# Filling the row of constants in KU on ScalarE instead of GpSimd, and an earlier place for one square root

### What does this kernel compute?

```python
def _L0_xattn_ref(x, latents, ln_m_g, ln_m_b, ln_l_g, ln_l_b, Wq, Wkv, Wout):
    x = layer_norm(x, ln_m_g, ln_m_b)          # the context, 4096 x 256
    lat = layer_norm(latents, ln_l_g, ln_l_b)  # 256 x 256
    q = lat @ Wq
    kv = jnp.concatenate([x, lat], axis=1) @ Wkv
    k, v = jnp.split(kv, 2, axis=-1)
    dots = jnp.einsum('bhid,bhjd->bhij', q, k) * scale    # 16 heads of 64
    attn = jax.nn.softmax(dots, axis=-1)
    return einsum('bhij,bhjd->bhid', attn, v) ... @ Wout

x = x + _L0_xattn_ref(ctx_1024, _layernorm(x, axis=-1), ...)
x = x + _L0_attn_ref(_layernorm(x, axis=-1), ...)
x = x + _L0_ffn_ref(_layernorm(x, axis=-1), ...)
```

### Which lines change?

GpSimd's memset of `KU[64:65]` (1 partition, 2 x 4352 elements of f16) goes. ScalarE writes the same row in two copies of 4352 elements each from one value in `spare`, broadcast; VectorE writes this value at its start. The copies stand in ScalarE's stream behind the latents' root and ahead of the first tile chain's root. The semaphores follow: TensorE waits for `row_filled` in place of the fifth `consts`. In the same stream the second chain's root moves from behind the scaled copies of the first group (`turn_step(0)`) to ahead of them, and ahead of the wait for the scales of the norm (`gb_up`).

```diff
@@ gpsimd
             nc.gpsimd.memset(vflat[:, :, XDH:XDH + 1], K_UP).then_inc(consts, 1)
             pool.wait_ge(consts, 4)
-            nc.gpsimd.memset(KU[64:65, :, :], ROW_UP).then_inc(consts, 1)
-            pool.wait_ge(consts, 5)
@@ scalar, prep
                 root(1 + 3, slice(0, IH))
+                act.wait_ge(row_unit, 1)
+                for h in range(2):
+                    last = nc.scalar.copy(KU[64:65, h, :], spare[64:65, 4:5].broadcast_to([1, NTOK]))
+                last.then_inc(row_filled, 1)
                 root(CHAIN0 + 3, slice(*CHAINS[0]))
                 norm_step(1)
                 norm_step(2)
+                root(CHAIN0 + LN_STEPS + 3, slice(*CHAINS[1]))
                 act.wait_ge(gb_up, 1)
                 turn_step(0)
-                root(CHAIN0 + LN_STEPS + 3, slice(*CHAINS[1]))
                 act.wait_ge(w_in, 16 * 3)
@@ vector
             nc.vector.memset(spare[:, 2:3], 0.0).then_inc(sums_read, AHEAD)
+            nc.vector.memset(spare[:, 4:5], ROW_UP).then_inc(row_unit, 1)
@@ tensor
             prep()
             pe.wait_ge(w_lo, 1)
-            pe.wait_ge(consts, 5)
+            pe.wait_ge(consts, 4)
+            pe.wait_ge(row_filled, 1)
             main()
```

More of the change, by code:

```diff
@@ L170, in cross_attention @@
         consts = sem("consts")
+        row_unit = sem("row_unit")
+        row_filled = sem("row_filled")
         w_hi = sem("w_hi")
```

### What did one profiled run look like?

The page is one execution under the profiler, slowest core; times in us unless marked ns, Lnnn a source line. Parts: engine busy times, 40 slices in busy tenths (PEclk is TensorE's granted clock), DMA queues, the critical chain, the costliest instruction groups (busy, mean ns, idle before and its releaser), DMA issues. The chain is left out here.

```text
span 595.9 us, 16438 instructions; the slowest of 8 cores (591.0 to 595.9 us)
## 1 busy us (share of the span) xinstructions
PE 553.0 (93%) x6614; PEld 426.2 (72%) x6614; DVE 481.1 (81%) x714; ACT 396.7 (67%) x813; POOL 191.6 (32%) x238
## 2 busy tenths in 40 slices
PE   0479999999999999999999999999999999897897
PEld 0345689568857986797589768966896679665796
DVE  7998878787887887798779787988797869777775
ACT  0686676668666856785578567756775677566663
POOL 6103720471056006600750174027204710133132
PEclk9979999999999999999999999999999999999999
DMA  7923631362155115511640264025203664170000
GB/s 187 261 37 87 140 95 29 88 142 66 29 120 118 58 35 123 118 49 42 141 117 25 56 145 120 21 69 135 49 2 82 146 180 153 22 243 2 3 2 10
DMA packets 48491, 52.87 MB, mean 89 GB/s; under 512 B 7584, under 2 KB 35616, under 8 KB 47904
## 3 DMA queue, kind: packets, MB, share of 16 engines
q1 hardware_dynamic: 48416, 51.83, 35.6%
HBM read 23.36 MB, written 0.13 MB: 39 GB/s over the span
## 5 line engine op out<-in xcount | busy, mean ns | idle before, releaser
L675 DVE TENSOR_TENSOR PL<-PR 128x1024 f16<-128x1024 f32 x136 | 166.4, 1228 | 38.6 <-ACT PR L505 37.6
L662 DVE TENSOR_REDUCE maxes<-psS 128x2 f32<-128x1024 f32 x128 | 150.8, 1220 | 32.5 <-PE psS L827 32.5
L505 ACT ACTIVATE PR<-psS 128x1024 f32<-128x1024 f32 x136 | 139.7, 1027 | 42.9 <-PE psS L839 42.8
L388 POOL TENSOR_TENSOR K_lo<-Kf,K_hi 128x512 f16<-128x512 f32 x56 | 64.8, 1157 | 249.9 <-ACT Kf L471 227.6
L395 POOL TENSOR_TENSOR VP<-Vf,VP 128x256 f16<-128x256 f32 x136 | 92.6, 681 | 44.4 <-ACT VP L498 30.6
L742 PE MATMUL psV<-Wqkv_hi,W_mid 128*128 128x128 f16 x1088 | 96.7, 220 | 0.7
L742 PEld LDWEIGHTS psV<-Wqkv_hi,W_mid 128*128 128x128 f16 x1088 | 74.5, 98 | 17.1 <-issue 2.7
L850 PE MATMUL psK<-VP,PR 128*128 128x129 f16 x1088 | 84.9, 221 | 1.3 <-ACT PR L505 1.3
L839 PE MATMUL psS<-QA,KS 128*128 128x256 f16 x544 | 82.3, 274 | 0.9
L839 PE MATMUL psS<-QB,KU 65*128 65x256 f16 x544 | 80.8, 273 | 0.0
L850 PEld LDWEIGHTS psK<-VP,PR 128*128 128x128 bf16 x1088 | 71.6, 98 | 7.8 <-ACT PR L505 3.3
(11 more groups left out here) (273 smaller groups left out, 746.7 us busy)
## 6 DMA issues: line engine op xcount, KB each, us to landing
KS<-K_hi SPq DMA_DIRECT2D x64, 128.0 KB, 2.3
KS<-K_lo SPq DMA_DIRECT2D x64, 128.0 KB, 2.4
KU<-K_hi SPq DMA_DIRECT2D x64, 128.0 KB, 2.4
W_early<-in_experts SPq DMA_DIRECT2D x6, 768.0 KB, 5.9
W_mid<-in_experts SPq DMA_DIRECT2D x6, 768.0 KB, 11.2
W_early<-in_ctx SPq DMA_DIRECT2D x4, 1024.0 KB, 11.5
W_late<-in_experts SPq DMA_DIRECT2D x5, 768.0 KB, 12.2
Wqkv_raw<-in_L_xattn_Wkv SPq DMA_DIRECT2D x16, 128.0 KB, 3.4
```

The source lines that it names most:

```text
L388: nc.gpsimd.tensor_tensor(K_lo[:, slot, cols], Kf[:, u % 2, 0:unit_width(u)], K_hi[:, slot, cols], ALU.subtract).then_inc(k_lo2, 1)
L505: nc.scalar.activation(PR[:, buf, :], psS[:, buf, :], ACT.Exp, scale=S_SCALE).then_inc(probs, 1)
L662: nc.vector.tensor_reduce(maxes[:, u, 2 * i:2 * i + 2], guesses[:, 2 * i:2 * i + 2, :], AX.X, ALU.max).then_inc(guess_read, 1)
L675: nc.vector.tensor_tensor(PL[:, buf, :], PR[:, buf, :], hi, ALU.subtract).then_inc(rest, 1)
```

### How long did it take before?

| what | us |
|---|---|
| time, median of 3 runs (lowest 601.59, highest 680.48) | 601.93 |
| the profiled execution: its own time | 597.58 |
| its span (slowest core; the eight are 591.0 to 595.9) | 595.9 |
| TensorE busy in 75 to 120 us | 44.68 of 45.00 |
| TensorE busy in 0 to 10, in 30 to 48 us | 0.00, 13.69 |
| VectorE busy in 10 to 17.3, 24 to 30, 30 to 48 us | 6.64, 6.00, 16.63 |
| ScalarE busy in 24 to 30, 30 to 48 us | 5.76, 15.52 |
| a ScalarE instruction of 256, 512, 1024 elements a partition from PSUM | 0.38, 0.60, 1.027 |
| the latents' root on ScalarE: start, length | 10.32, 0.20 |
| the first tile chain's root on ScalarE: start, length | 17.27, 0.21 |
| issue of the context's first, second, third transfer | 1.30, 4.45, 7.22 |
| first product of the first pair on TensorE | 48.03 |

### What happened to the run time?

The edit hardly moved the run time (-0.44%).

| | before | after |
|---|---|---|
| time, median of 7 runs, us | 601.93 | 599.51 |
| ratio of after to before | | 0.9956, 95% interval 0.9941 to 0.9972 |
| the profiled execution: time, span of the slowest core | 597.58, 595.9 | 598.34, 596.6 |
| start of the first pair on TensorE, mean of the 8 cores (lowest to highest) | 48.16 (48.03 to 48.51) | 45.21 (44.46 to 46.43) |
| second chain's reciprocal on VectorE, mean of the cores | 23.95 (23.95 to 23.96) | 21.07 (20.27 to 22.35) |

By the medians the kernel became 2.4 us faster, 0.40%; by the ratio, which is taken over the fast runs alone, 0.44%. The interval of the ratio, worked out on 601.93 us, is a saving of 1.7 to 3.6 us: clear of the noise and well inside 2%. The two profiled executions show nothing of it in their spans. That of before took 597.58 us, 4.35 less than the median of its kernel, that of after 598.34, 1.17 less.

A forecast was written before the change was run, and what follows sets the result against it. VectorE's chains, then saturated ScalarE behind the third chain, bound the preparation; TensorE is busy from the first pair on. 1.0 us past the transfers plus 1.2 from the root gives 2.2: 601.9 to 599.7 us, range 597.4 to 601.7.

The forecast's parts named there:

- The hold: VectorE's two-element step in the preparation, 4.94 to 10.08 us: GpSimd's memset holds VectorE up by 5.0 us; the change removes that.
- What the transfers leave of it: Second and third quarters, landing at 14.35 and 20.3 us, let VectorE's statistics come earlier by 1.8, then only 1.0 us.
- The root's move: Second chain's root no longer waits behind the scaled copies: 1.2 of VectorE's 1.30 us idle ahead of its reciprocal goes.
- The fill on ScalarE: Two copies on ScalarE, 3.8 us each, 7.6 together, end near 13.1 us, ahead of the first tile chain's root; no cost.
- The prediction's way to a slower kernel: ScalarE's broadcast copies at half rate end near 20.7 us, hold the first tile chain's root 3.2 us; about 604 us.
- The rest of the kernel: From the first pair on TensorE is busy 44.68 of 45 us, so the preparation's gain should reach the end whole.
- the sum: At the second chain's end: 1.0 us past the transfers plus 1.2 from the root, 2.2 us earlier; the third chain follows.

### Why was the prediction right, and which of its terms were off?

The prediction was 599.7 us, a saving of 2.2; measured were 599.51 and 2.4. The main cause is that GpSimd's memset of one partition held up VectorE: one VectorE step of two elements took 5.14 us, ending when the memset ended (10.08 and 10.04 us), and takes 0.17 us without it. With only the fill moved to ScalarE the kernel took 593.48 us beside 594.87 of before on the same chip, a second one, and TensorE's first pair of heads started 2.22 us earlier on the mean of the cores; with only the second chain's square root moved it took 594.0 and the pair started 0.91 us earlier.

- **The hold.** The prediction read from two timelines that the step waited for the memset. Shown: the same row filled by GpSimd in half as many, twice as wide elements ended at 6.42 us, and the step with it, at 6.44. So the memset held VectorE until it ended. The Trainium skill, page "SBUF — State Buffer", section "Who interferes with whom", says that VectorE and GpSimd share one pair of ports, that the one who comes second is fully blocked for the whole instruction of the first, and that a `tensor_scalar` can be of the kind that needs it while an instruction with two SBUF inputs collides only with a GpSimd instruction that reads. The traces agree: TENSOR_SCALAR was held for 5.14 us, BATCH_NORM_STATS2 and TENSOR_TENSOR in the same stretch took their usual 0.4 and 0.16 us under the memset, which reads nothing.
- **What the transfers leave of it.** The prediction said that of 5.0 us freed only 1.0 would be kept, as VectorE would meet the second and third quarters of the context. The mechanism was right: after the change all eight cores wait for the second quarter, seven of them 1.5 to 3.2 us and one 1.1. With this transfer issued ahead of four small loads the kernel took 591.12 us beside 594.87, 3.75 less, where the change alone saved 2.4 on the first chip. The size was off, and this is the term that was missed by most: 2.0 to 2.2 us were kept at the first pair, not 1.0 (2.22 with the fill alone; 2.95 for the whole change, less the 0.91 of the root). The landing times had been taken from one core, 14.35 and 20.3 us, and that core was among the latest for the third quarter, which set the 1.0. On the eight cores of the same trace the third quarter landed at 19.0 to 20.3 us, 19.6 on the mean. VectorE had turned to it at 21.29, so from this mean I estimate 1.7 us to keep. Measured after the change, VectorE turned to it at 19.5 us on the mean, 1.8 earlier. The first quarter, which the prediction left out, is now waited for on six cores, 0.32 to 1.38 us, but all of these wait for the second behind it.
- **The root's move.** The second chain's square root went ahead of the scaled copies on ScalarE. The prediction put this at 1.2 of VectorE's 1.30 us of idle time; alone it gave 0.91 on all cores. ScalarE is still at the normalizations when the root is asked for, and the reciprocal waits 0.39 us.
- **The fill on ScalarE.** Estimated at 7.6 us and free; it took 7.53 and ScalarE was idle for 0.98 us behind it on core 0. The Trainium skill, page "ScalarE: Activation LUTs", section "What ACT_TABLE_LOAD costs", puts an ACTIVATE with immediate scale and bias at 186 ns and 0.833 ns an element, with 93 ns of overlap between two. By these figures I estimate 7.53 us for the two copies, and the trace, which names them CAST, agrees to the last digit shown. The prediction's way to a slower kernel, copies at half that rate, did not come about. (By its own figures the first tile chain's root would have come 3.4 us later, 20.7 for 17.27, and not 3.2; its time of about 604 us stands.) The prediction had the fill end near 13.1 us; it ended at 13.50, still ahead of the root. With the second quarter's transfer issued earlier the fill did become a limit, on two cores, of 0.40 and 0.22 us.
- **The rest of the kernel.** The prediction passed the preparation's gain on to the end whole. Up to the first pair this holds: from the third chain's reciprocal on VectorE to the first pair it takes 14.7 to 15.2 us on every core, before and after. Behind it the runs do not tell. On the mean the first pair starts 2.95 us earlier and the time fell by 2.4, but 2.95 lies inside the interval of the saving, 1.7 to 3.6 us, so no loss on the way is shown. Nor is the core that starts last always the slowest. Before, the memset released VectorE at the same moment on every core, and the pairs started within 0.5 us of each other; after, they start from 44.46 to 46.43 us, but the core with the longest span of this execution, 596.6 us, started at 44.95, and the one that started at 46.43 had 592.5. (With the fill alone the last to start, at 47.59, was the slowest.) From the first pair to the end the slowest core took 547.9 us before and 551.6 after, and the clock of cores 0 to 3 was 0.98 to 0.99 there after the change, 1.00 before; no run separates this from the rest.

So the mechanism was right, and that the time was hit within 0.2 us is luck in part. The preparation gained 2.95 us and not the 2.2 of the sum: a term that was too small (what the transfers leave, 1.0 for 2.0) and one that was too large (the root, 1.2 for 0.9) met only in part, and the time's own spread, wider than what is left, covers the rest.

### What carries over to other kernels?

A tiny VectorE step that takes microseconds and ends at the same instant as a GpSimd instruction has probably been held by it; shorten the GpSimd instruction and see whether the end moves with it. Not every VectorE instruction is held, but what is queued behind the held one waits too, even when the GpSimd instruction covers a single partition. Moving that instruction to ScalarE, or making it half as long by writing wider words, frees VectorE or frees it sooner. How much of that is kept is set by the next thing the freed engine meets: look up when its data land, on all cores and not one. The spread stood in the transfers of the trace before, though an event that released every core at the same time hid it from VectorE's own timeline. Once the engine waits for a transfer, the order of issue in the queue is the next lever, and work put on an idle engine can become the limit again as soon as that one is pulled.

### What did the runs show of the hardware beyond what was expected?

- GpSimd's memset goes by elements, not bytes: 8704 elements of f16 in one partition take 7.345 us, the same bytes as 4352 elements of f32 take 3.72 us.
- What looks like the same hold shows in the preparation a second time, before and after, on every core: VectorE's TENSOR_SCALAR of 128x256, 0.40 us elsewhere, takes 1.25 us when it starts 0.1 us behind GpSimd's subtraction of two SBUF operands. No run changed that subtraction, so this is read from the rows and not shown by an experiment. VectorE and GpSimd of the kernel after, core 0:

```profile
23.43 0.40 DVE L591 TENSOR_SCALAR W_early<-W_early,mean,rstd 128x256 f32<-128x256 f32 x1
...
24.43 1.25 DVE L591 TENSOR_SCALAR W_early<-W_early,mean,rstd 128x256 f32<-128x256 f32 x1
...
24.33 2.36 POOL L374 TENSOR_TENSOR W_mid<-PR,W_mid 128x512 f16<-128x512 f32 x2 [21.69 <-DVE W_mid L599]
```

- The same 1024 KB transfer, issued at 4.0 to 4.8 us, became usable anywhere from 13.4 to 15.0 us among the eight cores of the profiled execution after the change.
